# Two-layer graph attention: a longer mixing lag, fewer f32 pairs, another split of g, u on GpSimd and a last chunk closed block by block

**Profile.** The page is one execution under the profiler, slowest core; times in us unless marked ns, Lnnn a source line. Parts: engine busy times, 40 slices in busy tenths (PEclk is TensorE's granted clock), DMA queues, the critical chain, the costliest instruction groups (busy, mean ns, idle before and its releaser), DMA issues.

```text
span 703.3 us, 17248 instructions
## 1 busy us (share of the span) xinstructions
PE 676.7 (96%) x7009; PEld 554.9 (79%) x7009; DVE 627.7 (89%) x1051; ACT 570.4 (81%) x743; POOL 53.9 (8%) x72
## 2 busy tenths in 40 slices
PE   4899999999999999999999999989999999999994
PEld 2588877777777777777777777889988888888884
DVE  4789799899999999999999999997999889898883
ACT  3998788888888889889888888887989779687661
POOL 3441001001001001001001001010000000000000
PEclk9999999999999999999999999999999999999998
DMA  8878576867677687776777777826997776786900
GB/s 250 289 237 269 181 223 228 266 198 244 222 242 225 229 261 244 242 234 220 240 240 238 218 241 234 209 62 122 176 197 175 172 175 153 169 195 135 196 16 18
DMA packets 210243, 142.17 MB, mean 202 GB/s; under 512 B 135344, under 2 KB 176880, under 8 KB 210160
## 3 DMA queue, kind: packets, MB, share of 16 engines
q1 hardware_dynamic: 209088, 138.85, 69.3%
q0 software_dynamic: 640, 2.10, 0.9%
q10 hardware_dynamic: 432, 0.07, 0.1%
HBM read 71.77 MB, written 35.68 MB: 153 GB/s over the span
## 4 chain that ended last, share of the span: by engine, by line
PE 68%; DVE 13%; issue 11%; ACT 5%; DMA 1%; POOL 1%; ACTq 0%; POOLq 0%; DVEq 0%
PE accs L687 11%; PE zp L689 11%; PE accs L563 9%; PE zp L538 5%; PE zp L534 5%; PE zp L536 5%; PE zp L535 5%; ACT gentle L807 3%; PE accs L566 3%; PE accs L567 3%; PE accs L569 3%; DVE split L1121 2%; DVE prob L1110 2%; PE accs L662 2%; PE zp L676 2%
## 5 line engine op out<-in xcount | busy, mean ns | idle before, releaser
L806 ACT ACTIVATE steep<-zp,shift,scale 128x1024 f32<-128x1024 f32 x128 | 153.9, 1203 | 61.3 <-PE zp L538 61.2
L689 PE MATMUL zp<-tables,split 128*128 128x258 f16 x784 | 173.0, 272 | 0.0
L687 PE MATMUL accs<-tables,mask 128*128 128x258 f16 x784 | 173.0, 273 | 0.0
L904 ACT ACTIVATE steep<-s_b,st 128x512 bf16<-128x512 f32 x256 | 161.2, 710 | 4.5 <-DVE split L1261 4.0
L807 ACT ACTIVATE gentle<-zp,shift,slope 128x1024 f32<-128x1024 f32 x128 | 153.3, 1198 | 0.0
L538 PEld LDWEIGHTS zp<-far,mask 128*128 128x128 bf16 x1024 | 79.1, 98 | 61.0 <-issue 1.1
L566 PE MATMUL accs<-hcat,split 128*128 128x129 f16 x672 | 119.5, 219 | 3.5 <-DVE split L1121 3.5
L567 PE MATMUL accs<-hcat,split 128*128 128x128 f16 x672 | 119.7, 222 | 0.0
L569 PE MATMUL accs<-hcat,split 128*128 128x129 f16 x672 | 119.3, 218 | 0.0
L1110 DVE TENSOR_TENSOR prob<-steep,gentle 128x1024 f32<-128x1024 f32 x84 | 102.4, 1219 | 14.2 <-ACT gentle L807 13.2
L1260 DVE TENSOR_TENSOR mask<-steep,adj_in 128x1024 bf16<-128x1024 bf16 x128 | 87.8, 686 | 19.7 <-PE zp L689 11.5
(11 more groups left out here) (179 smaller groups left out, 1018.8 us busy)
## 6 DMA issues: line engine op xcount, KB each, us to landing
adj_in<-in_adj_dram SPq DMA_DIRECT2D x64, 1024.0 KB, 6.2
mask_kept<-mask SPq DMA_DIRECT2D x64, 512.0 KB, 3.3
xs<-in_x_dram SPq DMA_DIRECT2D x8, 256.0 KB, 8.0
s_b<-st_kept SPq DMA_DIRECT2D x8, 256.0 KB, 4.1
out_dram<-u POOLq DMA_DIRECT2D x8, 256.0 KB, 4.7
adj_in<-mask_kept SPq DMA_TRANSPOSE x32, 6.4
w0all<-in_L_gnn_W_dram SPq DMA_DIRECT2D x1, 192.0 KB, 5.1
a1b<-in_L_gnn_a_dram SPq DMA_DIRECT2D x1, 128.0 KB, 4.2
```

The source lines that it names most:

```text
L687: nc.tensor.matmul(U[j][:, 0:HT], over[:, r, blk], tables[:, 0, t, :], start=False, stop=(t == T - 1), skip_group_check=True)
L689: mm = nc.tensor.matmul(V[j][:, 0:HT], under[:, under_slot(c * K + k), blk], tables[:, 1, t, :], start=False, stop=(t == T - 1), skip_grou ...
L806: nc.scalar.activation(steep[:, r, :], zp[r][:, :], ACT.Exp, bias=shift[:, 8:9], scale=scale0[:, 0:1])
L904: ins = nc.scalar.activation(relu[:, n % RELU_RING, i * CW:(i + 1) * CW], s_b[:, c % 2, :], ACT.Relu, bias=st[:, t, 1:2])
```

**Timings so far.**

| what | value |
|---|---|
| time, median of 3 runs (lowest to highest) | 706.57 us (705.28 to 707.09) |
| profiled execution: own time, span | 705.24 us, 703.3 us |
| busy, share of the span | PE 96%, DVE 89%, ACT 81%, POOL 8% |
| chain that ended last, by engine | PE 68%, DVE 13%, issue 11%, ACT 5% |
| mask conversion of one pair | DVE L1096 685 ns, ACT L800 1052 ns, each 128x1024 |
| u, 128x128, on DVE (L1150), x32 | 340 ns each |
| g of a chunk | DVE L1018 744 ns, ACT L813 0.68 us |
| first 512 rows of x landed; first exponential of layer one starts | 6.36 us, 19.06 us |
| first pair's logit products of 128x512; those of the second | 0.63 us; 0.38 us |
| output of the last chunk: its DMA's issue begins, span ends | 699.98 us, 703.3 us |
| idle of PE between 450 and 500 us, where layer two begins | 2.7 us |

**Task.**

```python
def layer0(h, adj, W, b):                    # W: 4 x 128; adj holds 0 and 1
    alpha = -9e15
    for k in range(4):
        e = leaky_relu((h * W[k]) @ h.T + b[k], 0.2)
        alpha = where(adj == k + 1, e, alpha)
    return softmax(alpha, axis=-1) @ h

def layer1(h, adj, W, a):
    h = h @ W
    e = leaky_relu((h @ a[:128]) + (h @ a[128:]).T, 0.2)
    return elu(softmax(where(adj > 0, e, -9e15), axis=1) @ h)

h = relu(layernorm(x)); x = x + layer0(h, adj, W0, b)
h = relu(layernorm(x)); x = x + layer1(h, adj, W1, a)
```

**Modification.** These things change together:

- The mix runs four pairs behind the logits instead of three (`LAG`), and every eighth pair after the first chunk is mixed in f32 instead of every fourth (`WHOLE`).
- Three odd pairs of each later chunk (3, 7 and 13) are converted by ScalarE instead of VectorE.
- h is kept times the square root of |w0|, and g is that times w0's sign (`flip_g`), one VectorE instruction for each chunk; `join_h`, `make_g` and `low_g` are gone.
- u of layer two is made by GpSimd (`make_u`) instead of VectorE.
- The first w0 loads are issued by SyncE after the first tile of x, not by ScalarE.
- TensorE does 24 instead of 14 transposes at its start, and 6 more behind the first `turn_h`.
- Some preparations of scales move behind the first `norm`.
- In the last chunk of layer two TensorE takes its last four pairs in one round, block after block, and each block of 128 rows is closed and stored by itself.
- The steps of closing, turning and projecting are renumbered for the new lag.

```diff
-LAG = 3
+LAG = 4
-WHOLE = 4
+WHOLE = 8
+ACT_ODD = (3, 7, 13)
-WARM_UP = 14
+WARM_UP, KEEP_WARM = 24, 6
+LAST_PAIRS = 4
...
+        def converter(p):
+            if p < K:
+                return "pool" if p % 2 else "dve"
+            return "act" if p % 2 == 0 or p % K in ACT_ODD else "dve"
...
+            for j in range(CB):
+                sp.wait_ge(res_made, C + j)
+                sp.dma_start(out[cols((C - 1) * CB + j), :], u[:, j, :]).then_inc(last_stored, 16)
...
+            def make_u(c):
+                xc = xs[:, cols(c, CW)].rearrange("p (b d) -> p b d", d=D)
+                pool.wait_ge(closing, 10 * c + 6)
+                wait(pool, u_turned, c)
+                for j in range(CB):
+                    t = c * CB + j
+                    nc.gpsimd.tensor_scalar(u[:, j, :], xc[:, j, :], mv[:, t, 0:1], rstd1[:, t:t + 1], ALU.subtract, ALU.mult
+                                            ).then_inc(u_made, 1)
...
             for c in range(C):
-                for q in range(0, K, ROUND):
-                    pe.wait_ge(sided, 2 * (c * K + q + ROUND))
+                last = K - LAST_PAIRS if c == C - 1 else K
+                for q in range(0, min(K, last + 1), ROUND):
+                    pairs = LAST_PAIRS if q == last else ROUND
+                    pe.wait_ge(sided, 2 * (c * K + q + pairs))
...
-                nc.scalar.activation(hT_hi[:, cols(g, CW)], turned_to(g), ACT.Copy, accum_out=h_part[:, g:g + 1]).then_inc(hT_high, 1)
+                nc.scalar.activation(hT_hi[:, cols(g, CW)], turned_to(g), ACT.Copy, scale=root[:, :], accum_out=h_part[:, g:g + 1]).then_inc(hT_high, 1)
...
-            def join_h(c):
+            def flip_g(c):
                 dve.wait_ge(hT_low, c + 1)
-                nc.vector.tensor_tensor(h_chunk[:, :], hT_hi[:, cols(c, CW)], hT_lo[:, cols(c, CW)], ALU.add).then_inc(hT_joined, 1)
-
-            def low_g(c):
-                dve.wait_ge(g_high, c + 1)
-                nc.vector.scalar_tensor_tensor(gT_lo[c % 2][:, :], h_chunk[:, :] if c else turned_to(0), w0n[:, 0:1], gT_hi[c % 2][:, :],
-                                               ALU.mult, ALU.subtract).then_inc(g_low, 1)
+                nc.vector.tensor_scalar(gT[:, c % 2, :, :], hT[:, :, cols(c, CW)], flip[:, :], None, ALU.mult).then_inc(flipped, 1)
...
             def high(p):
                 dve.wait_ge(maxed, p + 1)
-                dve.wait_ge(mixed, CB * (p - SPLIT_RING + 2))
+                dve.wait_ge(mixed, CB * (p - SPLIT_RING + 1))
...
+            def close1_last(j):
+                c, t = C - 1, (C - 1) * CB + j
+                xj = xs[:, cols(t)]
+                if j == 0:
+                    dve.wait_ge(res_made, c)
+                    dve.wait_ge(res_stored, 16 * c)
+                add_v(c, j)
+                dve.wait_ge(v_added, CB * c + j + 1)
+                nc.vector.tensor_tensor(num[:, j, :], w_sum[:, j, 0:TC], w_sum[:, j, TC:HT], ALU.add).then_inc(closing1, 1)
...
+                nc.vector.reciprocal(rden[:, j:j + 1], num[:, j, D:TC]).then_inc(closing1, 1)
...
+                nc.vector.tensor_tensor(xj, agg[:, j, :], xj, ALU.add).then_inc(high_made, 1)
+
+            def finish_last(j):
+                dve.wait_ge(elow_made, C + j)
+                dve.wait_ge(high_made, C + j)
+                nc.vector.scalar_tensor_tensor(u[:, j, :], low[:, j, :], -1.0, xs[:, cols((C - 1) * CB + j)],
+                                               ALU.add, ALU.add).then_inc(res_made, 1)
...
-            for step in range(5):
-                close1(C - 1, step)
+            for j in range(CB):
+                close1_last(j)
+                if j < CB - 1:
+                    finish_last(j)
             outside = load_flag(dve)
-            close1(C - 1, 5)
+            finish_last(CB - 1)
```

More of the change, by code:

```diff
@@ L40 @@
 SIDE_RING = 8
-LAG = 3
+LAG = 4
 AHEAD = 4
-WHOLE = 4
+WHOLE = 8
+ACT_ODD = (3, 7, 13)
 ROUND = 2
 EARLY_SUMS, KEEP_BASE0 = 13, 14
-WARM_UP = 14
[L47 to L50, removed]
+WARM_UP, KEEP_WARM = 24, 6
+LAST_PAIRS = 4
+FLIP_G = 12
+CLOSE = 4
+TURN_U, KEEP_U, PROJECT, KEEP_HW = 8, 14, 12, 1
+KEEP_ST, TURN_ST, KEEP_ROWS, STORE_S, SCALE_ROWS = 2, 4, 8, 6, 9
 FILL, TABLE_HIGH, TABLE_LOW = (10, 11), (12, 13), (14, 15)
@@ L91, in two_layer_graph_attention @@
         hs_keep = sb("hs_keep", [P, T // 4, HF], F32)
-        gT_hi = [sb(f"gT_hi{r}", [P, CW], F16) for r in range(2)]
-        gT_lo = [sb(f"gT_lo{r}", [P, CW], F16) for r in range(2)]
+        gT = sb("gT", [P, 2, 2, CW], F16)
         h_chunk = sb("h_chunk", [P, CW], F32)
@@ L117, in two_layer_graph_attention @@
         half = sb("half", [P, 1], F32)
+        rw0abs = sb("rw0abs", [P, 1], F32)
+        flip = sb("flip", [P, 1], F32)
+        rroot = sb("rroot", [P, 1], F32)
         scale0 = sb("scale0", [P, KINDS], F32)
@@ L200, in two_layer_graph_attention @@
         shift_ready, h_split = sem("shift_ready"), sem("h_split")
-        hT_joined, g_high, g_low = sem("hT_joined"), sem("g_high"), sem("g_low")
+        flipped = sem("flipped")
         adj_landed = [sem(f"adj_landed{r}") for r in range(ADJ_RING)]
@@ L220, in two_layer_graph_attention @@
             sem(s) for s in ("low_made", "high_made", "elow_made", "res_made", "res_stored"))
+        last_stored = sem("last_stored")
         h1_totaled, h1_spread, base1_kept = sem("h1_totaled"), sem("h1_spread"), sem("base1_kept")
@@ L290, in split_before, with converted_by @@
             return 0 if p <= K else (p - K) - (p // WHOLE - K // WHOLE)
-        def wait_converted(eng, p):
[L293 to L298, removed]
+        def converter(p):
+            if p < K:
+                return "pool" if p % 2 else "dve"
+            return "act" if p % 2 == 0 or p % K in ACT_ODD else "dve"
+        def converted_by(name, p):
+            return sum(converter(n) == name for n in range(p + 1))
+        def wait_converted(eng, p):
+            by = converter(p)
+            done = {"pool": converted_pool, "dve": converted_dve, "act": converted_act}[by]
+            eng.wait_ge(done, converted_by(by, p))
         def wait_block(eng, b):
@@ L372, in _ @@
             load_x(0)
+            sp.dma_start(w0all[:, 0, :], w0[0:1, :].to_broadcast([P, D])).then_inc(w0_landed, 16)
+            sp.dma_start(w0T[:, 0:1], w0[0:1, :].rearrange("k d -> d k"), allow_slow_non_contiguous=True).then_inc(w0_landed, 16)
+            sp.dma_start(bias0[:, :], b0.rearrange("(a k) -> a k", a=1).to_broadcast([P, KINDS])).then_inc(w0_landed, 16)
             load_x(1)
@@ L404, in _ @@
                 load_maskT(g)
+            for j in range(CB):
+                sp.wait_ge(res_made, C + j)
+                sp.dma_start(out[cols((C - 1) * CB + j), :], u[:, j, :]).then_inc(last_stored, 16)
             outside = load_flag(sp)
-            sp.wait_ge(res_stored, 16 * C)
+            sp.wait_ge(res_stored, 16 * (C - 1))
+            sp.wait_ge(last_stored, 16 * CB)
             def general():
@@ L488, in _ @@
                     make_rstd(GROUPS + c - 1)
+                    make_u(c - 1)
             make_rstd(GROUPS + C - 1)
-            for c in range(C):
+            make_u(C - 1)
+            for c in range(C - 1):
                 pool.wait_ge(res_made, c + 1)
@@ L500, in turn_h @@
                     pe.wait_ge(hT_low, g - 1)
-                if g == 2:
-                    pe.wait_ge(g_low, 1)
                 for b in range(CB):
@@ L526, in logits @@
                 wait_converted(pe, p)
-                pe.wait_ge(g_low, c + 1)
+                pe.wait_ge(flipped, c + 1)
                 if c == 0:
                     pe.wait_ge(hT_low, k // 2 + 1)
-                g_hi, g_lo = gT_hi[c % 2][:, :], gT_lo[c % 2][:, :]
+                g_hi, g_lo = gT[:, c % 2, 0, :], gT[:, c % 2, 1, :]
                 for i in range(2):
@@ L576, in turn_u @@
             def turn_u(c):
-                pe.wait_ge(u_made, c + 1)
+                pe.wait_ge(u_made, CB * (c + 1))
                 for j in range(CB):
@@ L602, in turn_st, with keep_going @@
                                     ident[:, :]).then_inc(st_turned, 1)
-            def warm_up():
-                for n in range(WARM_UP):
+            def keep_going(turns):
+                for n in range(turns):
                     nc.tensor.transpose(accs[0][:, cols(n % CB)], ident[:, :], ident[:, :])
             pe.wait_ge(ident_set, 4)
-            warm_up()
+            keep_going(WARM_UP)
             turn_h(0)
+            keep_going(KEEP_WARM)
             sum_rho()
@@ L678, in mix1_opening, with mix1 @@
                     mm.then_inc(mixed1, 1)
-            def mix1(c, q):
+            def mix1(c, q, pairs):
                 for j in range(CB):
-                    for k in range(q, q + ROUND):
+                    for k in range(q, q + pairs):
                         r = (c * K + k) % SIDE_RING
@@ L721, in _ @@
                     else:
-                        mix1(c, q)
+                        mix1(c, q, pairs)
```

(88 more changed lines are left out.)

**Forecast.** TensorE was taken to bound layer one; savings of 5 us (fewer f32 pairs), 3 (end), 1.5 (prelude) and 0.5 (layer two's start) were summed to 10 of 706.6 us, predicting 696.3 us, range 692.0 to 701.5 us.

**Outcome.** Slower: a run takes 5.3% more time than it did.

| | before | after |
|---|---|---|
| time, median (lowest to highest) | 705.92 us (705.25 to 707.09) | 743.43 us (742.94 to 745.40) |
| ratio, 95% interval | | 1.053 (1.051 to 1.056) |
| profiled execution: own time, span | 705.24 us, 703.3 us | 743.03 us, 740.8 us |
| busy: PE, DVE, ACT, POOL | 676.7, 627.7, 570.4, 53.9 us | 688.3, 631.6, 583.7, 137.6 us |
| mean granted clock of TensorE | 0.997 | 0.966 |

What follows compares the result with a forecast made beforehand.

Steps and rivals of the forecast that it cites:

- VectorE gives up u, 9.5 us.: Layer one: VectorE no longer makes u, 28 times 0.34 us, which helps offset 26.7 us of added splitting.
- The way to the other side: Layer one: seven split pairs in a row overload VectorE, TensorE waits 1.5 us a chunk, near 710 us; slower given 0.04.
- the 96% that was reckoned for a VectorE without u: Layer one: VectorE about 3 us lighter in a stretch 6 us shorter, so still some 96% busy and not bounding.
- Fewer f32 pairs: Layer one: fourteen pairs turn from f32 to split, 0.46 us each, 6.4 us off TensorE, of which 5 counted.
- The end: After TensorE's last product: closing block by block leaves a quarter, about 2.8 us; with SyncE's store, 3 us saved.
- The prelude: Before layer one: a shorter ScalarE chain and perhaps first logits at 0.38 instead of 0.63 us, 1.5 us saved.
- The start of layer two: Layer two's start: one more pair to mix while the others start, saving 0.5 us.
- Busy for all 50 us: Layer one before the change: in a 50 us stretch TensorE is busy for all 50, so it bounds.
- The sum: Whole kernel: savings add to 10 us of 706.6, predicted as 696.3 us.

**Why the prediction was wrong.**

The main cause of the measured outcome: GpSimd finishes u 4.3 to 5.0 us after TensorE has come to it, seven times in layer one, and behind each of these waits TensorE works at half clock for 2.7 to 5.6 us. Together that is 6.7 us a chunk, some 47 us in seven chunks. With u made by VectorE again, and all else of the change in place, the kernel took 697.1 us instead of 743.4; with u left on GpSimd and only its turn on TensorE moved back by two pairs, it took 698.1 us.

- **"VectorE gives up u, 9.5 us."** This is the step that failed. It counted what VectorE saves and gave GpSimd's side no duration and no deadline. GpSimd took 2.75 us for a tile that VectorE made in 0.34. On GpSimd u was ready 14.3 us after the statistics that it is made from, but TensorE, whose transposes of u stand at a fixed place of its queue, came to them 10.0 us after the statistics. With u moved alone, in the kernel before, it was ready after 10.4 us, and TensorE came after 14.2. So both sides moved by some 4 us, and by these numbers either shift alone would have left nearly no wait. The room shrank because the statistics come later while the turn of u stays at the same pair of logits: the change closes a chunk one pair (3.1 us) later, to suit the longer lag; the other 1.1 us has no run that tells its cause. The time of the four tiles grew from 7.1 to 11.4 us where VectorE has no gap beside them; that too has no run of its own. Moved alone, u on GpSimd cost nothing (705.4 us on both sides), and the rest of the change cost nothing without it: they meet in this wait.
- **The way to the other side** was put down as VectorE falling behind, near 710 us. This did not happen: with u on VectorE, the busiest case for it, TensorE was busy for 50 of 50 us in layer one. But the room was smaller than the 96% that was reckoned for a VectorE without u: it stood at 97.6% with u on GpSimd and its turn two pairs later, and at 98.8% with u on VectorE.
- **Fewer f32 pairs, "5 of the 6.4 us".** The mechanism was right: putting every fourth pair back in f32, instead of every eighth, cost 3.9 us with u on VectorE. In the steady part a chunk took 52.7 instead of 53.6 us, which is the forecast 0.46 us for each of two pairs. 1.2 us of the whole went at the handover to layer two, where TensorE waits 1.5 us for a split, and about 1 us in the first chunk, where the granted clock of the two traces differs (0.96 against 1.00 from 20 to 65 us).
- **The end, "saves 3 us": 0.** The step took a quarter of the closing as what is left behind the last product. But a block's closing is eight instructions, 2.5 us on VectorE, against 1.76 us of products, so the blocks queue there and the last result came 6.0 us after the last product, 5.3 before. Of these 6.0 us, 0.7 are an idle stretch of VectorE before its last instruction. The cheaper store gave back 0.7.
- **The prelude, the work ahead of layer one, "1.5 us"**: the first exponential of layer one started 1.1 us earlier (0.6 to 1.1 in the traces of the three other kernels that have it). The logits of the first pair did not run faster in spite of the added transposes; a 128x512 product took 0.63 us before and after.
- **The start of layer two, "0.5 us"**: not seen. The stretch from the last exponential to the first product was 8.4 us before and 10.1 us with u on VectorE. It now holds one more pair's mix (1.54 us) by the longer lag, so it came out 0.2 us dearer beyond that; with every fourth pair in f32 it was 8.9 us, 1.0 us cheaper beyond that.
- **Left out: the waits that the kernel before had.** "Busy for all 50 us" was read in a stretch between two waits of 0.4 us for a split, one in each chunk: TensorE was idle for 2.4 us between 76 and 430 us. With four pairs of lag and u on VectorE it was idle for none, and with every fourth pair still in f32 the rest of the change made 4.4 us. The lag need not be the reason: with u alone moved off VectorE and a lag of three, it was idle for none either.
- **The sum** is 10 us of 706.6, which is 696.6 and not 696.3 us; that changes nothing.

The mis-sized terms about cancel, which is luck: without the wait for u the change came to 697.1 us (u on VectorE) and 698.1 us (u on GpSimd, turned later), within the 692.0 to 701.5 us that were forecast for the whole.

**What to carry to other kernels.**

When work moves to another engine, its price is not what the first engine saves: write down when its inputs are ready, how long the new engine takes beside what its neighbours do at that moment, and at which place of the consumer's queue the result is wanted. If that comes out short, move the consumer's instruction before giving up the move; here two pairs were enough. A wait on the bounding engine costs more than its length when its clock falls behind it. And when a tail is cut into blocks, compare a block's time on each engine: the slowest sets how much can overlap.

**What the runs showed of the hardware.**

- A GpSimd tensor_scalar with two per-partition scalars on 128x128 f32 took 0.79 us with VectorE mostly idle beside it, 1.9 us beside VectorE's bf16 comparisons, and 2.4 to 3.6 us beside its f32 work without a gap. VectorE's own instructions grew by 0.15 us at most (1.22 to 1.36, 0.69 to 0.83). So the cost of the meeting falls on GpSimd almost alone. The Trainium skill, "SBUF — State Buffer", section "Who interferes with whom", says of VectorE's 2-port modes that whoever issues first gets the shared pair for the whole instruction, and the other is fully blocked. No run here shows in which mode VectorE's instructions ran. With its two-input instructions the order counted for GpSimd: a tile that had begun 0.16 us earlier took 0.79 us, one that began 0.19 us inside such an instruction took 3.61. But VectorE was not blocked for the rest of the earlier tile, 0.63 us: its instruction took 1.36 us instead of 1.22.
- Seven waits of 4.3 to 5.0 us of a TensorE that had been busy throughout were each followed by 2.7 to 5.6 us of work at 0.50 of the clock; waits of 1.5 to 1.8 us, in five of the kernels, were not.
- In the first logits, from 14 to 18 us, the granted clock reads 0.50 in the trace of the changed kernel, and 1.00 in the trace of the kernel before (0.50 in that of the kernel before with only u moved, from 9 to 18.5 us), though the 128x512 products took the same 0.63 us in both, against 0.38 us later on. At the start of a kernel the length of a known product is the surer sign of the level.
